# One core, eight batches of a three-part decoder layer: the last batch taken out of the loop and written out behind it

## The diff under test

The body of the loop becomes a function `batch(b, final)` on every engine. The loops run one turn less, and `batch(NB - 1, True)` follows them. With `final` the body leaves out all slots, the loads, stores, transposes and projections of batch b + 1, and the waits for them. One wait is added on TensorE. The host no longer appends the ninth batch of zeros.

```diff
 @block.sync
-            with sp.Fori(0, NB) as b:
+            def batch(b, final):
 ...
-                load_ctx(b + 1)
-                load_x(b + 1)
-                prepare(b + 1)
+                if not final:
+                    load_ctx(b + 1)
+                    load_x(b + 1)
+                    prepare(b + 1)
 ...
+            with sp.Fori(0, NB - 1) as b:
+                batch(b, False)
+            batch(NB - 1, True)
 # gpsimd, scalar, vector, tensor, alike:
-                    for s in SLOTS_AT[at]:
+                    for s in () if final else SLOTS_AT[at]:
                         slot(b + 1, s)
 ...
 @block.vector
-            batch(0)
-            with dve.Fori(0, NB - 1) as b:
+            batch(0, False)
+            with dve.Fori(0, NB - 2) as b:
                 add_out(b, 2)
                 add_out(b, 3)
-                batch(b + 1)
+                batch(b + 1, False)
+            add_out(NB - 2, 2)
+            add_out(NB - 2, 3)
+            batch(NB - 1, True)
             add_out(NB - 1, 2)
             add_out(NB - 1, 3)
 ...
 @block.tensor
                     if t >= 2:
                         pe.wait_ge(x1_ready, T * b + t)
+                    elif final:
+                        pe.wait_ge(attn_ready, T * b + t + 4)
 ...
-                transpose_x(b + 1)
+                if not final:
+                    transpose_x(b + 1)
                 second(0)
                 second(1)
-                project_key(b + 1)
-                transpose_g(b + 1)
+                if not final:
+                    project_key(b + 1)
+                    transpose_g(b + 1)
                 second(2)
 ...  (key_values, context_out, project_query, project_v, relative alike)
 ...
-    d = {"x": np.concatenate([a["x"], np.zeros((1, S, E), f)]), "ctx": np.concatenate([a["ctx_1024"], np.zeros((1, CTX, E), f)])}
+    d = {"x": a["x"], "ctx": a["ctx_1024"]}
```

More of the change, by code:

```diff
@@ L721, in _ @@
                 store_out(0)
-                first_window(b + 1, 0, quant_v)
+                if not final:
+                    first_window(b + 1, 0, quant_v)
                 store_out(1)
                 store_out(2)
-                first_window(b + 1, 1, quant_c)
-                store_eb(b + 1, 0, 2)
-                store_eb(b + 1, 0, 3)
+                if not final:
+                    first_window(b + 1, 1, quant_c)
+                    store_eb(b + 1, 0, 2)
+                    store_eb(b + 1, 0, 3)
                 store_out(3)
+            with sp.Fori(0, NB - 1) as b:
+                batch(b, False)
+            batch(NB - 1, True)
             sp.wait_ge(out_stored, 16 * T * NB + 1)
-            sp.wait_ge(k_loaded, 16 * 2 * len(LOADS_K) * (NB + 1) + 1)
+            sp.wait_ge(k_loaded, 16 * 2 * len(LOADS_K) * NB + 1)
             for k in range(2):
-                sp.wait_ge(win_loaded[k], 16 * (T * 2 * NB + 1) + 1)
+                sp.wait_ge(win_loaded[k], 16 * T * 2 * NB + 1)
             for g in range(NG):
-                sp.wait_ge(q_loaded[g], 16 * (T * NB + 1) + 1)
+                sp.wait_ge(q_loaded[g], 16 * T * NB + 1)
             for t in range(2):
-                sp.wait_ge(bias_stored[t], 16 * (NB + 1) + 1)
+                sp.wait_ge(bias_stored[t], 16 * NB + 1)
         @block.gpsimd
@@ L853, in _, with batch @@
             pads(0)
-            with pool.Fori(0, NB) as b:
+            def batch(b, final):
                 def slots(at):
-                    for s in SLOTS_AT[at]:
+                    for s in () if final else SLOTS_AT[at]:
                         slot(b + 1, s)
@@ L905, in _ @@
                     slots(("h", f))
-                    if f == NORM_AT:
+                    if f == NORM_AT and not final:
                         root(pool, rstd[:, 0:T], x_var, x_rstd, b + 2)
-                add_bo(b + 1)
+                if not final:
+                    add_bo(b + 1)
                 def finish_xq(i):
@@ L922, in _ @@
                 root(pool, rstd[:, 0:XQ], t_var, t_rstd, TROOTS * b + 4)
[L923 to L927, removed]
+                if not final:
+                    key_rest(b + 1)
+                    far_rest(b + 1)
+                    last_part(b + 1, 0)
+                    pool.wait_ge(kvt_psum, 2 * (b + 2) + 1)
+                    pool.sem_inc(waits_alone, 1)
                 finish_xq(0)
                 root(pool, rstd[:, XQ:2 * XQ], t_var, t_rstd, TROOTS * b + 5)
-                last_far(b + 1)
-                query_rest(b + 1)
+                if not final:
+                    last_far(b + 1)
+                    query_rest(b + 1)
                 divide(0)
-                last_part(b + 1, 1)
+                if not final:
+                    last_part(b + 1, 1)
                 finish_xq(1)
@@ L937, in _ @@
                 divide(2)
-                far_edge(b + 1, 0, 0)
-                far_edge(b + 1, 0, 1)
+                if not final:
+                    far_edge(b + 1, 0, 0)
+                    far_edge(b + 1, 0, 1)
                 finish(1)
@@ L942, in _ @@
                 finish(2)
-                pool.wait_ge(quant_v, NQ0 + (b + 1) * QPB + 1)
-                pool.sem_inc(waits_alone, 1)
-                margins(0)
+                if not final:
+                    pool.wait_ge(quant_v, NQ0 + (b + 1) * QPB + 1)
+                    pool.sem_inc(waits_alone, 1)
+                    margins(0)
                 finish(3)
[L947 to L955, removed]
+                if not final:
+                    margins(1)
+                    far_edge(b + 1, 0, 2)
+                    far_edge(b + 1, 0, 3)
+                    pool.wait_ge(ht_psum, T * (b + 1) + 1)
+                    pool.sem_inc(waits_alone, 1)
+                    pads(b + 1)
+                    pool.wait_ge(xqT_psum, NXQ * (b + 1) + 1)
+                    pool.sem_inc(waits_alone, 1)
+                    values(b + 1)
                 st.close()
+            with pool.Fori(0, NB - 1) as b:
+                batch(b, False)
+            batch(NB - 1, True)
         @block.scalar
@@ L1067, in _, with batch @@
             copy_m(0)
-            with act.Fori(0, NB) as b:
+            def batch(b, final):
                 def slots(at):
-                    for s in SLOTS_AT[at]:
+                    for s in () if final else SLOTS_AT[at]:
                         slot(b + 1, s)
@@ L1161, in _ @@
                         slots(("h", f))
-                evac_g(b + 1, 1)
+                if not final:
+                    evac_g(b + 1, 1)
                 def copy_xq(i):
@@ L1182, in copy_hq @@
                     act.activation(hqT[0:FLAST, t % 2, 5, :], bank(7, 128, 256, FLAST), ACT.Copy).then_inc(ht_ready, 1)
[L1184 to L1192, removed]
+                if not final:
+                    copy_xn(b + 1)
+                    copy_key(b + 1)
+                    copy_gt(b + 1)
+                    key_part0(b + 1)
+                    far_part0(b + 1)
+                    key_part1(b + 1)
+                    far_part1(b + 1)
+                    copy_m(b + 1)
+                    copy_query(b + 1)
                 copy_xq(0)
-                query_part0(b + 1)
+                if not final:
+                    query_part0(b + 1)
                 silu(0)
-                query_part1(b + 1)
-                copy_v(b + 1)
-                copy_r(b + 1, 0)
+                if not final:
+                    query_part1(b + 1)
+                    copy_v(b + 1)
+                    copy_r(b + 1, 0)
                 silu(1)
-                store_band(act, b + 1, 0)
-                copy_r(b + 1, 1)
+                if not final:
+                    store_band(act, b + 1, 0)
+                    copy_r(b + 1, 1)
                 copy_xq(1)
                 silu(2)
-                store_band(act, b + 1, 1)
-                copy_r(b + 1, 2)
+                if not final:
+                    store_band(act, b + 1, 1)
+                    copy_r(b + 1, 2)
                 silu(3)
-                copy_r(b + 1, 3)
+                if not final:
+                    copy_r(b + 1, 3)
                 copy_hq(0)
@@ L1211, in _ @@
                 copy_hq(3)
+            with act.Fori(0, NB - 1) as b:
+                batch(b, False)
+            batch(NB - 1, True)
         @block.vector
@@ L1339, in add_out, with batch @@
                 dve.tensor_tensor(yout[:, t, :], x2[:, t, :], bank(t % 2, 0, E), ALU.add).then_inc(out_ready, 1)
-            def batch(b):
+            def batch(b, final):
                 def slots(at):
-                    for s in SLOTS_AT[at]:
+                    for s in () if final else SLOTS_AT[at]:
                         slot(b + 1, s)
@@ L1539, in batch @@
                 stats_x2(0)
-                copy_gt(b + 1)
-                far_keys(b + 1)
+                if not final:
+                    copy_gt(b + 1)
+                    far_keys(b + 1)
                 scale_xq(0)
                 add_x2(2)
```

(48 more changed lines are left out.)

## What the kernel has to compute

```python
# x: [8, 512, 256], ctx_1024: [8, 1601, 256]; _layernorm and ln are over the last axis
# 1. self-attention, 16 heads of 16, rel_k and rel_v picked by clip(j - i, -20, 20)
attn = softmax((q @ k.T + einsum('bhqd,qkd->bhqk', q, rk2)) / 4)
x = x + (attn @ v + einsum('bhqk,qkd->bhqd', attn, rv2)) @ Wo.T + bo
# 2. cross attention, 16 heads of 64, then an MLP
Q = _layernorm(x)
qn, kn = l2norm(ln(Q) @ wq), l2norm(ln(ctx) @ wk)
y = Q + ((qn @ kn.T) @ (ln(ctx) @ wv)) @ wo + bo
x = x + y + gelu(ln(y) @ w1 + b1) @ w2 + b2
# 3. feed-forward, fq rounds blocks of 16 to a four-bit grid
h = silu(fq(_layernorm(x)) @ fq(w_gate).T) * (fq(_layernorm(x)) @ fq(w_up).T)
x = x + fq(h) @ fq(w_down).T
```

## Where the time went without the edit

| What | Value |
|---|---|
| profiled execution | 3123.3 us |
| its span | 3121.5 us |
| TensorE (PE) busy | 2691.9 us (86%) |
| DVE / ScalarE (ACT) / GpSimd (POOL) busy | 57% / 39% / 42% |
| granted TensorE clock, mean | 0.946 of full speed (2.4 GHz) |
| clock from 2866 to 2901 us (PE busy 30.69 of 35 us) | 0.86 |
| clock from 3012 to 3097 us | 1.00 |
| chain of waits: the last attention output is weighed from | 2843.58 us |
| chain: the first band tile is weighed from | 2849.95 us for 2.82 us |
| chain: DVE ends its last rounding at | 3107.83 us |
| chain: DVE adds the last output tile at | 3117.05 us for 0.42 us |

### Profiler output for the unedited kernel

One profiled execution on the slowest core, in us unless ns is written; L12 is line 12 of the kernel. 1 busy time (PEld: TensorE's weight loads), 2 busy tenths in 40 slices (PEclk: granted clock), 3 DMA queues, 4 the chain that ended last, 5 costly groups with the idle time before them and its releaser, 6 DMA issues.

```text
span 3121.5 us, 51792 instructions
## 1 busy us (share of the span) xinstructions
PE 2691.9 (86%) x15346; PEld 1844.6 (59%) x15346; DVE 1772.3 (57%) x4053; ACT 1219.7 (39%) x2184; POOL 1295.8 (42%) x1038
## 2 busy tenths in 40 slices
PE   3687899788997899878997899978998889978998
PEld 2465566555665656555665556656575656655565
DVE  5746545666456654665456564656546664565636
ACT  1237223453235423362234532364234622354323
POOL 2543344424434244433444254343444344342544
PEclk8899899989999899998999999999999989998999
DMA  8518001860048300780028500582007800394006
GB/s 241 123 33 196 29 0 49 179 157 1 7 99 194 86 1 7 166 188 25 1 57 184 144 1 7 114 195 69 1 15 168 202 1 1 78 193 114 1 7 135
DMA packets 487136, 270.72 MB, mean 87 GB/s; under 512 B 218619, under 2 KB 482644, under 8 KB 483540
## 3 DMA queue, kind: packets, MB, share of 16 engines
q1 hardware_dynamic: 449636, 260.78, 34.6%
q10 hardware_dynamic: 37152, 5.90, 1.9%
HBM read 136.11 MB, written 130.50 MB: 85 GB/s over the span
## 4 chain that ended last, share of the span: by engine, by line
PE 63%; DMA 10%; DVE 8%; issue 8%; SPq 5%; ACT 4%; POOL 2%; ACTq 0%; DVEq 0%; POOLq 0%
PE PS L1574 58%; DMA prob_scr<-arena 9%; PE PS L1577 5%; SPq L599 1%; ACT arena L1084 1%; DVE arena L479 1%; SPq L587 1%; ACT arena L1091 1%; SPq L578 1%; POOL rstd L429 1%; SPq L682 1%; DVE arena L1284 0%; DVE qrc L453 0%; DVE arena L477 0%; DVE cbn L1251 0%
## 5 line engine op out<-in xcount | busy, mean ns | idle before, releaser
L1574 PE MATMUL PS<-arena 128*17 128x128 f32 (+6 forms) x6864 | 806.7, 316 | 141.7 <-ACT arena L1084 127.6
L1574 PEld LDWEIGHTS PS<-arena 128*17 128x17 f32 (+3 forms) x6864 | 542.1, 127 | 347.3 <-ACT arena L1084 164.1
L1577 PE MATMUL PS<-ident,arena 128*128 128x128 f32 x3362 | 541.8, 290 | 106.3 <-DVE arena L1277 39.7
L1577 PEld LDWEIGHTS PS<-ident,arena 128*128 128x128 f32 x3362 | 406.7, 148 | 295.4 <-issue 143.6
L1356 DVE CUSTOM_DVE_ANT_0 PS<-PS,arena 128x512 f32<-128x512 f32 x512 | 346.4, 707 | 230.5 <-DMA arena<-bias_scr 138.1
L1574 PE MATMUL PS<-cwk,arena 128*128 128x512 f32 (+1 forms) x936 | 470.5, 627 | 2.7 <-ACT arena L977 2.7
L429 POOL TENSOR_TENSOR crn<-crn,mhalf 128x8 f32<-128x8 f32 (+1 forms) x234 | 419.3, 1798 | 123.8 <-DVE crn L1265 122.1
L1084 ACT ACTIVATE arena<-PS,nmax 128x512 f32<-128x512 f32 x512 | 344.3, 700 | 205.6 <-DMA prob_scr<-arena 145.3
L972 ACT ACTIVATE arena<-PS 128x512 f32<-128x512 f32 (+1 forms) x234 | 139.6, 597 | 683.5 <-PE PS L1574 683.5
L869 POOL TENSOR_TENSOR arena<-arena,mass_mask 128x512 f32<-128x512 f32 x128 | 163.8, 1280 | 410.1 <-ACT arena L1084 391.1
L1574 PEld LDWEIGHTS PS<-cwk,arena 128*128 128x128 f32 (+1 forms) x936 | 181.6, 199 | 147.1 <-issue 133.1
(11 more groups left out here) (161 smaller groups left out, 3684.6 us busy)
## 6 DMA issues: line engine op xcount, KB each, us to landing
arena<-bias_scr SPq DMA_DIRECT2D x130, 336.0 KB, 4.4
prob_scr<-arena SPq DMA_DIRECT2D x128, 336.0 KB, 4.9
bias_scr<-arena SPq DMA_DIRECT2D x132, 256.0 KB, 5.4
q_scr<-arena SPq DMA_DIRECT2D x144, 128.0 KB
arena<-q_scr SPq DMA_DIRECT2D x132, 128.0 KB, 5.5
arena<-k_scr SPq DMA_DIRECT2D x18, 768.0 KB, 12.1
arena<-prob_scr SPq DMA_DIRECT2D x128, 80.0 KB, 4.1
arena<-far_scr SPq DMA_DIRECT2D x18, 546.0 KB, 7.5
```

Of the source, the lines that this page charges most:

```text
L1574: return pe.matmul(o, l, r, start=start, stop=stop, **kw)
L1577: return pe.transpose(o, i, ident[0:i.shape[0], 0:i.shape[0]])
```

## On the chip

New time over old: 0.9693, so faster.

The changed kernel takes 3027.74 us (median of four runs, 3022.67 to 3029.97) beside 3122.62 us for the one before (median of four, 3119.86 to 3126.41): a ratio of 0.9693, 95% interval 0.9676 to 0.9710, or 94.9 us less. The profiled execution has a span of 3020.9 us.

What follows compares the result with a forecast made beforehand. From about 2850 us TensorE's one list, the last batch's tail plus a ninth batch's context steps, sets the end. Stages give 97 us less, some 6 us taken off for clock and gaps: 3033 us, 3014 to 3052.

Steps and rivals of the forecast that it cites:

- The end is set by TensorE, in one list: From about 2850 us, TensorE works through batch eight's serial tail and a ninth batch's context steps in one list, setting the end.
- The 136 us of TensorE work removed: Key projections, outer products, 65-row tile, transposes and projections behind the MLP: estimated 136 us, on or beside the path.
- The stages left: Last batch's chain from 2849 us, walked stage by stage without the ninth batch, from band and output projection to the end.
- 97 us less: Total shortening of the last batch's stages, before some 6 us are taken off for clock and gaps.
- The mechanism in the queries: Each query tile runs projection, square, sum, root and scaling in turn, some 11 us, through the same PSUM banks.
- The added wait on TensorE: In band and output projection, forecast about 21 us, the added wait holds the projections back a little.
- The term for the clock: Some 6 us taken off the gain for a lower granted clock with TensorE idle more often and gaps between engines.
- The way to a slower kernel: Half clock all tail, some 115 us of TensorE work taking twice as long, new code loading late: about 3135 us; slower 0.02.

## Afterwards

### Why the prediction was right, and where it was off

The prediction was 3033 us, 3014 to 3052, faster; measured were 3027.7 us.

**The main cause is the ninth batch's work in the tail of the last batch** (the tail is the time from the first band tile to the end). It is work for a batch that does not exist, done ahead of the last batch's own operations on in-order engines, and with it gone the tail fell from 271.6 to 176.2 us, by 95.4. With the last batch written out and nothing left out of it the time stayed within what can be measured (ratio 0.9986, interval 0.9969 to 1.0002), so the new place of the code is not the cause. With only the 26 context steps put back the tail of the last batch took 254 us instead of 176, against 272 before: the steps are worth 78 us, and the transposes, projections, copies and transfers behind the MLP together some 17 to 19; what each of these parts is worth stays open.

**"The end is set by TensorE, in one list": half right, the step that failed.** Two kernels put back parts of the context steps: one their matmuls and transposes on TensorE without any waits, the other their operations on DVE, ScalarE and GpSimd. In the query stretch the step holds: with TensorE's part alone it took 85.6 us, with the whole steps 90.4, with neither 61.4. Up to the queries it does not: TensorE's part alone added 23 us (51.4 against 28.7), the other engines' part alone 29 us (57.8), and the whole 41 us (69.9). There DVE's list, with the steps' statistics and scalings between the additions and norms of the main line, bound as much as TensorE's. In the whole tail TensorE's part alone added 48 us and the others' 36, where the whole added 78 and the prediction let TensorE carry it all. The 48 are low: with TensorE's part back the granted clock was 1.00 throughout, which saved the last batch's own matmuls some 10 us (below), so TensorE's part is worth some 58 by this estimate. The total did not suffer, since it was taken from what is left of the chain and not from what was removed.

**The 136 us of TensorE work removed** were added up from groups that overlap in time: all groups of the tail before add up to 266.6 us, where TensorE was busy for 245.1. Its busy time fell by 111 us, also because what was left took longer: the same groups, transposes aside, add up to 115.0 us before and 125.2 after. The forecast did not rest on the 136.

**The stages left.** The prediction walked through the tail without the steps, and was close: band and projection 21 us (measured 21.5), layer norm 9 (7.3), queries 57 (61.4), first product 16 (17.7), feed-forward to the last rounding 60 (55.6), and an end of 13.7 that stays (12.7; from the end of the last rounding it was 12.8 before). Its "97 us less" before the correction add up to 96 by these stages, and compare with 95.4 in the traces. The mechanism in the queries was right too: one tile's projection, square, sum, root and scaling ran in turn, and at full clock a tile took 10.6 us (from 2900.90 to 2911.52) where 11 were forecast; the two tiles ahead of it, with slow projections, took 13.5 and 13.9. The errors of 4 us in the queries and in the feed-forward have opposite signs. The added wait on TensorE, of which a small delay was feared, does not show: from the first band tile to the queries TensorE waits only for DVE's layer norm (5.5 and 0.9 us).

**The term for the clock was too small, and yet not needed.** The prediction took off 6 us for a lower clock and gaps. In the changed kernel two of the four query projections took 6.64 and 6.70 us, the third 3.71; the 32 matmuls of the MLP's first product were busy for 16.9 us instead of 14.5; and the third of the last down products took 4.71 instead of 3.02. Added up, 6 + 2.4 + 1.7, that is about 10 us on the path, 6 of them in the queries, which were forecast 4 us too short. The MLP's first product before and after, and the down product before (after it is 3008.65 4.71 in the chain):

```profile
L1574 PE MATMUL PS<-arena,w 128*128 128x512 f32 x32 | 14.5, 595 | 0.9 <-DVE arena L1498 0.9
L1609 PE MATMUL PS<-arena,w 128*128 128x512 f32 x32 | 16.9, 696 | 0.9 <-DVE arena L1527 0.9
...
3109.13 3.02 PE PS L1574 x12
```

But the stages as forecast add up to 176.7 us, and 176.2 were measured with this cost of the clock inside. So by this estimate the rest of the stages was forecast some 10 us too long, and that the two errors cancel is luck; the 6 us taken off on top are most of the 5 us by which 3033 is too long. In windows of the changed kernel, from the first layer norm on:

```profile
2866.19:2873.46 7.27, 1.97 (x9) 1.53 (x9) 4.68 (x18) 0.78 (x1) 2.16 (x2) 0.70 0.00 1
2873.46:2880.12 6.66, 6.63 (x8) 2.52 (x8) 0.00 (x0) 0.00 (x0) 0.00 (x0) 0.56 0.00 0
2880.12:2887.00 6.88, 0.00 (x0) 0.00 (x0) 2.62 (x3) 1.02 (x1) 3.59 (x2) 0.69 0.00 0
2887.00:2893.70 6.70, 6.70 (x10) 2.84 (x11) 0.00 (x0) 0.00 (x0) 0.00 (x0) 0.55 0.00 0
2893.70:2900.90 7.20, 4.55 (x25) 3.58 (x23) 3.27 (x5) 1.51 (x2) 3.60 (x2) 1.00 0.02 3
2900.90:2904.60 3.70, 3.70 (x10) 1.74 (x11) 0.70 (x2) 0.00 (x0) 0.00 (x0) 1.00 0.00 0
```

The slow projections, at a granted clock of 0.56 and 0.55 (close to the lower level of 1.2 GHz), come behind a norm in which TensorE worked for 1.97 of 7.27 us and behind 6.88 us without any work; the third, at 1.00, comes behind a stretch in which it worked for 4.55 of 7.20 us. With TensorE's part of the context steps put back alone, the granted clock is 1.00 in every stretch, and the same 32 projections take 14.5 us:

```profile
L1609 PE MATMUL PS<-cwq,arena 128*128 128x512 f32 x32 | 14.5, 595 | 0.9 <-DVE arena L1479 0.9
```

The Trainium skill says on its page "TensorE: Matmul & The Clock Gate", section "What's actually happening", that the throttled state is the default and that activity releases it; this trace agrees (0.56 and 0.55 against 1.00).

**The way to a slower kernel** was a half clock through the whole tail. It came in parts only: 0.81 and 0.83 up to the MLP, 0.94 in the feed-forward. A cost of the code behind the loops did not show in the kernel that was only written out. The price named for it, about 3135 us, does not come out of the prediction's own figures: 3027 us and another 115 make 3142.

### What to carry to other kernels

A software pipeline that prepares the next turn in the gaps of this one also prepares a turn that does not exist; cutting it from the last turn gives back what it added to the path there, here 95 us, where TensorE's busy time fell by 111; for the copied code no cost showed (ratio 0.9986 with nothing left out). Price such a cut by walking through the chain that remains, engine by engine, not by adding up what is removed: with work interleaved on several in-order engines, TensorE's part (48 us) and the others' part (36 us) each lengthen the path by themselves, and together by less than their sum (78 us, of which the estimate above gives TensorE more than 48). Leave room for the clock where the cut leaves TensorE idle.

### What was not expected of the hardware

- Work that waits can cost twice. Up to the queries the same 244 matmuls were busy for 50.2 us at a granted clock of 1.00 when they waited for nobody, and for 59.8 us at 0.88 when they waited for 10 us in between.
- The kernel before takes 3122.62 us in the first comparison and 3163.58 us beside the experiments, 1.3% more, at a slightly lower mean clock (0.946 in the profiled execution of the one, 0.935 to 0.941 in the 14 of the other). Since the tail has nearly the same length in both (271.6 us, and 273.6 with the last batch only written out), the difference lies ahead of it. The transfers took longer there: for the same bytes the main DMA queue has 36.2% of a span of 3154.1 us instead of 34.6% of 3121.5 (packets, MB, share of 16 engines; the kernel before, then the one only written out):

```profile
q1 hardware_dynamic: 449636, 260.78, 34.6%
q1 hardware_dynamic: 449636, 260.78, 36.2%
```

That is 6% more transfer time. Whether it makes the 41 us, or the lower clock does, is not shown.
